# Loading one node-tile number per matmul instead of 32 ahead of them, in a graph network's edge spreading

### What does this kernel compute?

```python
for i in range(depth):                       # depth 2
    h_nb = x @ W0[i] + b0[i]
    agg = segment_sum(h_nb[edge_src], edge_dst, num_segments=n)
    ...
messages = x[src] @ W + b                    # the last layer
out = segment_sum(messages, dst, num_segments=num_nodes)
```

### What was edited?

The loop over rounds no longer loads 32 numbers at its top. Each matmul is preceded by a load of its own number, and the waits for the one-hots and for the free banks come after the load of the group's first matmul, and of the fifth.

```diff
                 with pe.Fori(0, ROUNDS) as i:
-                    node_tiles = load_node_tiles(nc, g, mybir.EngineType.PE, i, size=STAGES * GROUP)
                     for r in range(STAGES):
                         q = i * STAGES + r
-                        pe.wait_ge(onehot_t_ready, q + 1)
-                        for half, kept in enumerate((kept0, kept1)):
-                            pe.wait_ge(kept, q + 1)
-                            for k in range(half * HALF, (half + 1) * HALF):
-                                last = nc.tensor.matmul(
-                                    ps_rows[:, k:k + 1, 0:DEG], g.node_onehot_t[:, r % 2, k, :],
-                                    g.parts[:, bass.ds(node_tiles[r * GROUP + k], 1), :], start=True, stop=True)
-                            last.then_inc(expanded, 1)
+                        for k in range(GROUP):
+                            node_tile, = load_node_tiles(nc, g, mybir.EngineType.PE, q * GROUP + k, size=1)
+                            if k == 0:
+                                pe.wait_ge(onehot_t_ready, q + 1)
+                            if k % HALF == 0:
+                                pe.wait_ge((kept0, kept1)[k // HALF], q + 1)
+                            last = nc.tensor.matmul(
+                                ps_rows[:, k:k + 1, 0:DEG], g.node_onehot_t[:, r % 2, k, :],
+                                g.parts[:, bass.ds(node_tile, 1), :], start=True, stop=True)
+                            if k % HALF == HALF - 1:
+                                last.then_inc(expanded, 1)
```

### What does the profiler show before the change?

How to read it: one execution, slowest core, us unless ns; L and a number is a source line. 1 busy time by engine, 2 the same in 40 slices (tenths; PEclk the granted TensorE clock), 3 DMA queues, 4 the chain that set the end, 5 groups by cost and what they waited for, 6 DMA issues and landing times. The chain is left out here.

```text
span 19755.2 us, 241642 instructions
## 1 busy us (share of the span) xinstructions
PE 8476.1 (43%) x56921; PEld 7024.8 (36%) x56922; DVE 10885.6 (55%) x20976; ACT 1730.5 (9%) x4211; POOL 10560.8 (53%) x10371
## 2 busy tenths in 40 slices
PE   0016000344444445444444456654345633563456
PEld 0015000244443444434444355654114611451146
DVE  8996000355554555555555666666335733674357
ACT  0000000000000000000000011110221122112210
POOL 2467775377774777747777367776004500450045
PEclk9999999555555555555555566666557855785577
DMA  0000000343343344433443333333567356735674
GB/s 7 0 1 1 1 1 22 80 104 104 104 104 68 104 104 104 103 68 104 103 105 104 72 100 99 100 99 83 152 170 230 116 157 170 234 107 146 170 226 136
DMA packets 1622884, 2007.41 MB, mean 102 GB/s; under 512 B 424249, under 2 KB 1153267, under 8 KB 1622248
## 3 DMA queue, kind: packets, MB, share of 16 engines
q0 software_dynamic: 427520, 861.25, 18.4%
q1 hardware_dynamic: 970140, 732.93, 12.4%
q10 hardware_dynamic: 224784, 409.31, 7.4%
HBM read 1441.41 MB, written 443.43 MB: 95 GB/s over the span
## 5 line engine op out<-in xcount | busy, mean ns | idle before, releaser
L1403 POOL DMA_INDIRECT arena<-gat_table,idx_stage x5280 | 5214.9, 988 | 2375.8 <-issue 1655.8
L2100 POOL DMA_INDIRECT arena<-edge_rows,idx_stage x1488 | 1485.3, 998 | 4403.4 <-ACT idx_stage L2088 3960.6
L1331 PE MATMUL ps_sum<-arena 128*128 128x100 f32 x14080 | 3096.7, 410 | 498.2 <-DVE arena L1711 415.9
L1331 PEld LDWEIGHTS ps_sum<-arena 128*128 128x128 f32 x14080 | 2934.5, 317 | 566.7 <-issue 566.7
L1326 DVE TENSOR_TENSOR acc<-acc,ps_sum 128x100 f32 x7040 | 1807.8, 257 | 1462.6 <-issue 470.7
L2018 PE MATMUL ps_rows<-arena 128*128 x5280 | 1354.5, 413 | 2347.6 <-issue 2090.3
L1287 POOL DMA_INDIRECT arena<-kv_table,idx_stage x1760 | 1757.1, 998 | 764.7 <-issue 562.1
L1982 DVE CAST acc<-ps_rows 128x1152 bf16<-128x1152 f32 x660 | 896.0, 1358 | 2206.0 <-PE ps_rows L2018 2206.0
L1518 PE MATMUL ps_dst<-arena 128*128 x5280 | 758.0, 189 | 2618.0 <-DVE arena L1317 2389.7
L619 POOL DMA_INDIRECT edge_pairs<-pair_stage,place_stage x1664 | 1595.2, 959 | 507.9 <-issue 507.9
L2018 PEld LDWEIGHTS ps_rows<-arena 128*128 128x128 bf16 x5280 | 615.3, 117 | 3086.4 <-issue 2862.9
(11 more groups left out here) (297 smaller groups left out, 10570.1 us busy)
## 6 DMA issues: line engine op xcount, KB each, us to landing
edge_rows<-acc SPq DMA_DIRECT2D x660, 592.0 KB, 6.8
arena<-arena SPq DMA_DIRECT2D x660, 400.0 KB
dloc_rows<-dloc_row_dram ACTq DMA_DIRECT2D x889, 256.0 KB
acc<-dloc_row_dram ACTq DMA_DIRECT2D x672, 256.0 KB
arena<-gat_table,idx_stage POOLq DMA_INDIRECT x5280
arena<-kv_table,idx_stage POOLq DMA_INDIRECT x1760
edge_pairs<-pair_stage,place_stage POOLq DMA_INDIRECT x1664, 2.1
arena<-edge_rows,idx_stage POOLq DMA_INDIRECT x1488
```

Source lines behind the costliest of these rows:

```text
L1331: last = nc.tensor.matmul(ps_sum[:, k // 4, (k % 4) * P:(k % 4) * P + width], onehot[:, r, k, :], rows[:, r, k, 0:width], start=True, stop ...
L1403: nc.gpsimd.indirect_dma_start(out=g.gat_ring[:, r, k, :], out_offset=None, in_=g.gat_table[:, :], in_offset=bass.IndirectOffsetOnAxis(ap= ...
L2100: nc.gpsimd.indirect_dma_start(out=bf16_ring[:, r, k].rearrange("p s w -> p (s w)"), out_offset=None, in_=g.edge_rows[:, :], in_offset=bas ...
```

### How fast was the old version?

| | |
|---|---|
| time, median of 3 runs | 19784.53 us (19756.91 to 19788.31) |
| profiled execution, its own time | 19757.33 us |
| its span | 19755.2 us |
| mean granted TensorE clock | 0.663 |
| TensorE busy | 8476.1 us (43%) |
| VectorE busy | 10885.6 us (55%) |
| ScalarE busy | 1730.5 us (9%) |
| GpSimd busy | 10560.8 us (53%) |
| matmuls of the spreading (L2018) | 5280, 1354.5 us busy |

### Did it help?

New time over old: 1.0312, so slower.

| | before | after |
|---|---|---|
| time, median | 19786.42 us (19756.91 to 19795.12, 4 runs) | 20396.54 us (20394.38 to 20402.2, 4 runs) |
| ratio | | 1.0312, 95% interval 1.0294 to 1.0329 |
| span of the profiled execution | 19755.2 us | 20394.3 us |
| median round of the spreading | 20.55 us | 24.14 us |

The changed kernel is slower by 3.1%, 610 us. All of it lies where the change acts. The time from the first to the last matmul of the spreading, summed over its three calls, grew from 3343.8 to 3977.1 us, by 633 us; the rest of the launch took 16,411 us before and 16,417 us after.

The account below looks back on a forecast made before the run. The prediction took TensorE's sequencer, fetching numbers, to bound the spreading stage; 165 rounds x (20.6 - 16.7) us saved about 640 us, with all else untouched, giving 19,140 us, range 18,650 to 19,950.

Parts of the forecast that it names:

- What bounds the stage: Spreading stage: TensorE's sequencer bounds it, standing still 10.4 us of each 20.6 us round while it fetches 32 numbers.
- Matmuls run under the fetches: Spreading stage: each matmul, 0.29 us at the low clock, runs under the next number's fetch.
- the price of a turn: Spreading stage, one fetch and its matmul: 0.33 plus about 0.15, near 0.5 us, so a round of 16 to 17 us.
- the 0.15: Added address arithmetic and a fetch on its own, per number in the spreading: estimated at 0.1 to 0.2 us.
- The 0.33 us: TensorE's fetch in the spreading: one number costs at most 10.4 / 32 = 0.33 us.
- The case without overlap: Spreading, if fetches and matmuls did not overlap at all: a round of 10.4 + 9.1 = 19.5 us, still 180 us saved.
- The way to the other side: Spreading: lone fetches show whole latency, 0.7 us a turn, 22.4 us a round, 20,080 us; slower by over 0.2% had chance 0.24.
- The floor of 14 us from the DMA engines: Spreading: a round can't go far under 14 us, as DMA engines are busy 0.65 of 20.6 us, 13.4 us.

### Why was the prediction wrong?

- **What bounds the stage: right.** It was said that TensorE's sequencer stands still for 10.4 us in each round of 20.6 us of the spreading while it fetches 32 numbers. The fetch is one instruction of 10.26 us, and with one number a round in its place a round took 12.56 us.
- **Matmuls run under the fetches: right.** A matmul of 418 ns lies under the next load in the instruction records, and with 32 single loads ahead of all matmuls a round took 26.5 us against 24.14 us in turn.
- **The step that failed: the price of a turn.** A turn is one load and its matmul. It was put at 0.33 us for the fetch, as 32nd part of the long one, and about 0.15 us for what the change adds to it, near 0.5 us, and a round at 16 to 17 us. Measured were 0.754 us and 24.14 us. The load took 0.407 us in the mean, 0.287 us and 0.120 us on top for the loads slowed by a store. The added address arithmetic and its gaps took 0.168 us; the 0.15 was an estimate with no row behind it, and it was near. The largest part of the miss was put at nothing: the matmul's time on the array does run under the next fetch, but the sequencer's own work for the matmul, its address arithmetic and issue, does not, and that is 0.133 us. Waits, the loop's end and the head of each group add 0.046 us, also put at nothing.
- **The 0.33 us hid two things.** A number in a batch costs 7.52 / 32 = 0.235 us when no store runs, and the stores raised it to 0.32 us. A single number costs 0.287 us in the load alone and 0.455 us with its arithmetic and gaps. Read as a price per number, the long load made single loads look free.
- **The main cause of the slowdown.** A single load, with the arithmetic and gaps that each one brings, holds the sequencer for 0.455 us against 0.235 us a number in a batch, without stores beside either, and the sequencer does nothing of its own meanwhile. In the kernels as measured, with stores, fetching went from 10.2 us a round to 18.4 (13.0 for the loads, 32 x 0.168 = 5.4 for arithmetic and gaps). The rest of the round went from 10.3 us to 5.7, as the copies and the matmuls' time on the array now run under the loads. That is 8.2 us lost and 4.6 gained, 3.6 us a round. The half that makes the loads single was also measured by itself: with all of them still ahead of the matmuls the kernel took 20778.64 us, about 990 us more than before; putting them in turn gave about 380 us back.
- **The case without overlap left out a term.** It was said that a round would take 19.5 us, and still save time, if fetches and matmuls did not overlap at all. That was the old fetch and the matmuls, without the added arithmetic (32 x 0.15 = 4.8 us by the forecast's own estimate) and without the copies. With 32 single loads all ahead of the matmuls, where no matmul runs under a load, a round took 26.5 us.
- **The way to the other side had the sign right and the mechanism wrong.** It was said that a lone fetch shows its latency because its number is used at once, 0.7 us a turn and 20,080 us. With every number loaded one matmul earlier the kernel still took 20327.22 us, 0.3% less than the changed one. It is not the use that waits; the load holds the sequencer. A lone load took 0.287 us against 0.235 us a number in a batch, so there was little latency to show, and that 0.7 us came near the measured turn is luck.
- **The floor of 14 us from the DMA engines was wrong.** It was the busy share of 0.65 times the round. With nearly no fetching a round fell to 12.56 us, with the share shown as 1.13, so share times period is not a bound.
- **The stores matter less to the difference than they seem.** The slow loads add 3.9 us a round to the changed kernel, about all of its loss if read there alone. Without stores in both kernels, one run each, the changed one is still 531 us slower (20187.34 against 19656.62 us), as the batch is slowed as well (10.26 against 7.52 us).

The Trainium skill, Advanced Engine Details and Errata, section Sequencer Loop, has a control instruction run in the sequencer while other engine instructions can be read and queued. The trace agrees that the matmul issued ahead of a load runs on under it; no run here shows a matmul queued during a load, as in the spreading address arithmetic of the sequencer's own stands between each load and the next matmul. The Trainium skill's page DMA: Bandwidth & Descriptors, section Latency and other measured facts, puts the floor of a `tensor_load` at about 600 ns and tells of unrolling four times to spread it. This case's traces show a median of 287 ns for one number on TensorE's sequencer and of 949 ns for four on VectorE's, so here the measurement decides.

### What carries over to other kernels?

Count the sequencer's instructions for each piece of work, those that issue the matmul itself included, and compare their sum with the array's time for it: where a register load stands between two short matmuls, the load's full time and its address arithmetic are paid once a matmul, and loading earlier doesn't hide them. Of the three sizes run here (1, 8 and 32 numbers a load) the middle was the best: a load of 8 numbers a group keeps the batch's price per number and is short enough that the copies of one group run under it (19166.03 us, 3.0% faster than before). And before a long instruction is divided by its count to get a price, look at what ran beside it.

### What did the runs show of the hardware that was not expected?

- A register load of TensorE's sequencer from SBUF took 0.287 us for one number, 1.92 us for eight and 7.52 us for 32, close to a straight line of 0.05 us and 0.235 us a number. It took 763 ns in the mean for one number while packets of a store out of SBUF ran, and 286 ns beside a transfer into SBUF of the ids. The Trainium skill's page SBUF — State Buffer says near its top that the engine ports and the DMA ports are separate sides that can't contend; no run here shows by which side the sequencer's load goes, but beside a store it took longer, and without stores in the kernel none took over 299 ns from 14500 to 15000 us.
- A load of many numbers is one instruction, and none of the sequencer's own instructions behind it started before it ended: ScalarE and VectorE were idle for over 10 us a round because of it.
- With the numbers already in registers the sequencer issued a matmul with a register address every 0.133 us (the median from one address arithmetic to the next in the kernel with loads of eight).
